# A two-layer attention kernel on one Trainium2 core: queries and keys turned dense and spread by DMA, half the transposes of TensorE

### What is the reference?

```python
h = _ln(x, ln1_g, ln1_b)
q = (h @ sa_wq + sa_bq).reshape(Bx, Lx, H, HD) * scale     # H = 16 heads of HD = 16
k = (h @ sa_wk + sa_bk).reshape(Bx, Lx, H, HD)
v = (h @ sa_wv + sa_bv).reshape(Bx, Lx, H, HD)
q = _apply_rope(q, cos[:Lx], sin[:Lx]);  k = _apply_rope(k, cos[:Lx], sin[:Lx])
a = _attn(q, k, v, causal=True).reshape(Bx, Lx, E)
x = x + (a @ sa_wo + sa_bo)
...   # the same with keys and values from the context y, not causal
h = _ln(x, ln3_g, ln3_b)
return x + (jax.nn.gelu(h @ fc1_w + fc1_b) @ fc2_w + fc2_b)
```

### What does the change do?

The sum of the rotated parts now stays dense: qkf holds q and k with 16 columns a head, 512 in all, so one tile's q and k are turned by four transposes (trqk_s), and four for cross attention (trqk_c). ACT copies the bank once to qkst. There the rows are head by head, 16 each. SP spreads them with two DMAs per attention to the even rows of the 32-row groups of qkt, which holds q and k. The odd rows are constants, written once before the loop by ten small DMAs: row 31 of k is ones, row 31 of q takes the maxima, rows 1, 3 and 5 hold the blocks that make attention causal. ACT rounds q from qkt (qr), POOL rounds k from it (kr). p2 reads qkt directly. The score matmuls of p1 now contract 31 rows.

The tile of values has 17 columns a head instead of 32, read 32 wide. All orders of steps are new, the lags grow (TensorE up to 11 slots behind, 7 before), rings are longer (cw 6, vaug_s 3, vaug_c 4, xres_c 4), and steps use other banks. Waits are dropped or added to suit.

```diff
-MX = HD + NF
+MX = 2 * HD - 1
+VW = HD + 1
...
-        qkz = sb("qkz", [P, 2 * H, 2 * HD])
-        qcz = sb("qcz", [P, H, 2 * HD])
-        kcz = sb("kcz", [P, H, 2 * HD])
...
+        qkf = {c: sb(f"qkf_{c}", [P, 2 * E]) for c in "sc"}
+        qkst = {c: sb(f"qkst_{c}", [P, G, P]) for c in "sc"}
+        qkt = {c: ring(f"qkt_{c}", [P, 2 * G, P], 2) for c in "sc"}
...
+            sp.wait_ge(st_zero, 1)
+            for c in "sc":
+                for b in range(2):
+                    sp.dma_start(qkt[c][b][MX:P:32, G:2 * G, :], d["c_ones"]).then_inc(ld_rows, 16)
+            for b in range(2):
+                for j in range(NF):
+                    sp.dma_start(qkt["s"][b][2 * j + 1:P:32, :, :], d["c_blocks"][j]).then_inc(ld_rows, 16)
...
+            def spread(c, t, landed):
+
+                for h in range(2):
+                    sp.dma_start(qkt[c][t % 2][0:P:2, h::2, :],
+                                 qkst[c][64 * h:64 * h + 64, :, :]).then_inc(landed[t % 2], 16)
...
-            def trq_s_(t):
-                if live(t):
-                    need(pe, s["kt_c"], done(t - 2))
-                    transposes(A0, qz["s"].rearrange("p h e -> p (h e)"), G).then_inc(s["trq_s"], 1)
...
+            def trqk_s_(t):
+                if live(t):
+                    need(pe, s["h3_lo"], done(t - 6))
+                    if t <= 5:
+                        need(pe, s["addqk"], done(t))
+                    transposes(A0, qkf["s"][:, :], G).then_inc(s["trqk_s"], 1)
+
+            def trqk_c_(t):
+                if live(t):
+                    need(pe, s["addkc"], done(t))
+                    need(pe, s["ftan"], done(t - 6))
+                    if t <= 3:
+                        need(pe, s["v_s"], done(t + 4))
+                    transposes(B0, qkf["c"][:, :], G).then_inc(s["trqk_c"], 1)
...
             def p1c_(t):
                 if live(t):
                     need(pe, s["kr_c"], done(t))
-                    heads(qt["c"], kr["c"], HD, True).then_inc(s["p1c"], 1)
+                    need(pe, s["qr_c"], done(t))
+                    heads(qt["c"], kr["c"], MX, True).then_inc(s["p1c"], 1)
...
             def trf_(t):
                 if live(t):
+                    need(pe, s["ot_s"], done(t + 7))
...
+                    transposes(B0, x3[t % R][:, :], KC).then_inc(s["trf"], 1)
...
+            def qr_c_(t):
+                if live(t):
+                    need(act, dqk_c[t % 2], 32 * (t // 2 + 1))
+                    copy(qt["c"][:, :, :], qkt["c"][t % 2][:, 0:G, :], s["qr_c"])
...
             def kr_c_(t):
                 if live(t):
-                    need(pool, s["kt_c"], done(t))
+                    need(pool, dqk_c[t % 2], 32 * (t // 2 + 1))
                     rounded("c", t)
```

More of the change, by code:

```diff
@@ L435, in pv_s_ @@
                 if live(t):
-                    need(pe, s["ot_c"], done(t - 2))
                     pv("s", t, B0)
@@ L460, in qc_ @@
                     need(pe, s["x2t_lo"], done(t))
-                    split3_k(B0[:, 0:E], (x2t_hi, x2t_lo), "cq").then_inc(s["qc"], 1)
-            def trq_c_(t):
-                if live(t):
-                    need(pe, s["ot_s"], done(t + 1))
-                    if t >= TILES - 1:
-                        need(pe, s["addqc"], done(t))
-                    transposes(B0, qcz[:, :, :].rearrange("p h e -> p (h e)"), G).then_inc(s["trq_c"], 1)
+                    split3_k(A1[:, 0:E], (x2t_hi, x2t_lo), "cq").then_inc(s["qc"], 1)
             def p1c_(t):
@@ L582, in kvc_ @@
                 if live(t):
-                    need(pe, s["ct_lo"], done(t))
-                    split3_k(A1[:, :], (ct_hi, ct_lo), "ckv").then_inc(s["kvc"], 1)
+                    need(pe, s["fexp"], done(t - 6))
+                    if t <= 5:
+                        need(pe, s["qks"], done(t + 3))
+                    split3_k(A0[:, :], (ct_hi, ct_lo), "ckv").then_inc(s["kvc"], 1)
             def vcw_(t):
                 if live(t):
-                    need(pe, s["tqk"], done(t + 3))
@@ L631, in _ @@
+                kvc_(u - 4)
+                p1s_(u - 2)
+            steps(slot, 11)
         @block.vector
@@ L638, in _ @@
                 dve.memset(z[c][:, :, :], 0.0)
-            for wide in (qkz, qcz, kcz):
-                last = dve.memset(wide[:, :, HD:2 * HD], 0.0)
+            for wide in (*qkt["s"], *qkt["c"]):
+                last = dve.memset(wide[:, :, :], 0.0)
             last.then_inc(st_zero, 1)
-            dve.wait_ge(st_zero, 1)
-            for c in "sc":
-                dve.memset(kz[c][:, :, MX:MX + 1], 1.0)
-            for j in range(NF):
-                dve.memset(qz["s"][32 * j:32 * j + 32, :, HD + j:HD + j + 1], 1.0)
-                for b in range(j + 1, G):
-                    dve.memset(kz["s"][32 * b:32 * b + 32, :, HD + j:HD + j + 1], AFTER)
             for v in (*vaug["s"], *vaug["c"]):
-                dve.memset(v[:, :, HD:2 * HD], 1.0)
+                dve.memset(v[:, :], 1.0)
             dve.memset(mhalf[:, :], -0.5)
@@ L802, in rinv_s_ @@
                 if live(t):
-                    need(dve, s["ot_s"], done(t))
+                    if t <= 6:
+                        need(dve, s["ot_s"], done(t))
                     inverse("s")
@@ L1007, in _ @@
+                frec_(u - 11)
+                max_s_(u - 3)
+                x2_(u - 7)
+                zt_s_(u - 3)
+                hla_(u - 8)
+                norm_s_(u - 4)
+                rotkc_(u - 5)
+                addqc_(u - 5)
+                addkc_(u - 5)
+                hlb_(u - 8)
+            steps(slot, 11)
         @block.scalar
@@ L1288, in shape_constants @@
         "c_ident": np.eye(P, dtype=f),
+        "c_ones": np.ones((G, G, P), f),
+        "c_blocks": np.stack([np.broadcast_to(np.stack([(p // 32 == j).astype(f)] * G + [np.where(p // 32 > j, AFTER, 0.0).astype(f)] * G),
+                                              (G, 2 * G, P)) for j in range(NF)]),
         "c_rope_c": np.concatenate([cos, cos], 1),
```

516 lines of the change are left out of this document (250 added, 266 removed).

### What did one profiled run look like?

How to read it: one execution, slowest core, us unless ns; L and a number is a source line. 1 busy time by engine, 2 the same in 40 slices (tenths; PEclk the granted TensorE clock), 3 DMA queues, 4 the chain that set the end, 5 groups by cost and what they waited for, 6 DMA issues and landing times.

```text
span 3208.1 us, 95131 instructions
## 1 busy us (share of the span) xinstructions
PE 3098.6 (97%) x39884; PEld 2640.9 (82%) x39884; DVE 2488.9 (78%) x5326; ACT 2214.6 (69%) x4737; POOL 1331.9 (42%) x2180
## 2 busy tenths in 40 slices
PE   3799999999999999999999999999999999999997
PEld 2678888888888888888888888888888888888886
DVE  3688788787777877877877887887887878778774
ACT  0367777777777777777777777777777777777775
POOL 0344444444444444444444444444444444444432
PEclk7799999999999999999999999999999999999999
DMA  3000000000000000000000000000000000000000
GB/s 87 22 15 26 24 24 26 24 27 23 23 27 24 22 27 24 22 27 24 22 27 24 22 27 24 22 27 24 24 26 24 27 23 24 27 24 22 27 17 13
DMA packets 103596, 81.50 MB, mean 25 GB/s; under 512 B 32384, under 2 KB 102912, under 8 KB 103168
## 3 DMA queue, kind: packets, MB, share of 16 engines
q1 hardware_dynamic: 103168, 75.41, 8.2%
HBM read 56.49 MB, written 16.78 MB: 23 GB/s over the span
## 4 chain that ended last, share of the span: by engine, by line
PE 79%; DVE 18%; issue 1%; ACT 1%; SPq 1%; DMA 0%; POOL 0%; POOLq 0%; DVEq 0%; ACTq 0%
PE sc L379 14%; PE A L353 7%; PE A L354 6%; PE A L355 6%; PE B L348 5%; PE C L353 5%; PE A L348 4%; PE B L430 4%; PE A L571 4%; PE C L355 4%; PE C L354 4%; PE B L441 3%; DVE rs_kc L724 3%; DVE ot_c L740 3%; DVE ot_s L740 3%; PE B L353 2%
## 5 line engine op out<-in xcount | busy, mean ns | idle before, releaser
L1181 POOL TENSOR_TENSOR kcf<-tkc,rope_c 128x256 f32<-128x256 f32 x128 | 107.4, 839 | 718.7 <-DVE tkc L718 718.7
L1019 ACT ACTIVATE pt_s<-sc 128x512 f32<-128x512 f32 x512 | 264.6, 603 | 88.0 <-PE sc L369 88.0
L353 PE MATMUL A<-h_hi,w_f_hi 128*128 128x256 f32 x1024 | 309.2, 302 | 8.6 <-ACT qtm_s L1012 0.8
L731 DVE TENSOR_REDUCE z_s<-sc 128x8 f32<-128x1024 f32 x256 | 301.7, 1221 | 11.4 <-PE sc L369 5.9
L731 DVE TENSOR_REDUCE z_c<-sc 128x8 f32<-128x1024 f32 x256 | 300.6, 1217 | 0.2
L354 PE MATMUL A<-h_lo,w_f_hi 128*128 128x256 f32 x1024 | 287.6, 281 | 0.0
L355 PE MATMUL A<-h_hi,w_f_lo 128*128 128x256 f32 x1024 | 287.4, 281 | 0.0
L1181 POOL TENSOR_TENSOR qkf<-tqk,rope_c 128x512 f32<-128x512 f32 x128 | 181.0, 1414 | 241.3 <-DVE tqk L715 241.3
L1019 ACT ACTIVATE pt_c<-sc 128x512 f32<-128x512 f32 x512 | 264.6, 603 | 21.7 <-PE sc L379 20.3
L1186 POOL TENSOR_TENSOR rstd<-bmv,eps_t 128x1 f32<-128x1 f32 x384 | 84.8, 221 | 449.0 <-DVE bmv L898 290.6
L718 DVE TENSOR_TENSOR cw<-A,bias_t 128x256 f32<-128x256 f32 x128 | 54.3, 425 | 265.2 <-PE A L578 258.4
(11 more groups left out here) (229 smaller groups left out, 10767.6 us busy)
## 6 DMA issues: line engine op xcount, KB each, us to landing
xt_f<-in_x_t SPq DMA_DIRECT2D x128, 128.0 KB, 2.3
rows_in<-in_x SPq DMA_DIRECT2D x128, 128.0 KB, 2.2
rows_in<-in_ctx_t SPq DMA_DIRECT2D x128, 128.0 KB, 2.2
out<-o_out SPq DMA_DIRECT2D x128, 128.0 KB, 1.7
qtm_s<-zt_s SPq DMA_DIRECT2D x512, 2.0 KB
qtm_c<-zt_c SPq DMA_DIRECT2D x512, 2.0 KB
pt_s<-in_L_xattn_fc_w SPq DMA_DIRECT2D x1, 1024.0 KB, 5.0
rows_in<-in_L_xattn_fc_w SPq DMA_DIRECT2D x1, 1024.0 KB, 5.7
```

The lines of the kernel that those rows point to most:

```text
L353: pe.matmul(out, a_hi, b_hi, start=first, stop=False, skip_group_check=True)
L731: dve.tensor_reduce(out, sc[:, 2 * h:2 * h + 2, :].rearrange("p r (g k) -> p r g k", g=G), AX_X, ALU.max, negate=True).then_inc(signal, 1)
L1019: act.activation(pt[c][:, r, :, :].rearrange("p g q -> p (g q)"), sc[:, r, :], ACT.Exp).then_inc(signal, 1)
L1181: pool.tensor_tensor(out[:, :].rearrange("p (h e) -> p h e", e=HD), t[:, :].rearrange("p (h e) -> p h e", e=HD), rope_c[:, :].unsqueeze(1) ...
```

### How long did it take before?

| | |
|---|---|
| time of three runs | 3207.03, 3208.08, 3211.53 us (median 3208.08) |
| the profiled execution | 3209.9 us, span of its instructions 3208.1 us |
| busy: PE, PEld | 3098.6 us (97%), 2640.9 us (82%) |
| busy: DVE, ACT, POOL | 2488.9 us (78%), 2214.6 us (69%), 1331.9 us (42%) |
| chain that ended last | PE 79%, DVE 18%, the rest 1% each or less |
| DMA | 81.50 MB, the issued ones 8.2% of 16 engines' span |

### What did the forecast say?

TensorE's instruction stream was taken as the bound. Per tile 1.15 us of transposes saved less 0.2 of waits, 128 x 0.95 = 122 us, with ends +22, took the profiled 3209.9 to 3110, adjusted to 3108 us; range 3066 to 3172.

### Faster or slower?

The kernel now needs 4.5% less time.

| | before | after |
|---|---|---|
| median of 4 runs, us | 3209.04 (3207.03 to 3211.53) | 3066.52 (3064.30 to 3066.98) |
| ratio, 95% interval | | 0.9554 (0.9538 to 0.9571) |
| span of the profiled run, us | 3208.1 | 3062.5 |
| period in the steady part, us | 23.96 | 22.71 |
| tile loop starts at, us | 76.9 | 80.95 |

The forecast was 3108 us with 3066 to 3172 around it: the sign and the mechanism came out, but the gain is 142.5 us where 100 were forecast, and the median lies at the low end of the range. The span shrank by 145.6 us. The period accounts for 128 x 1.25 = 160 us; the ends gave back 145.6 less that, 14 us (forecast 22).

What follows compares the result with a forecast made beforehand.

Steps and rivals of the forecast that it cites:

- Bound: TensorE's stream: TensorE's instruction stream sets the period, 23.96 us before; other engines' waits cost nothing unless TensorE waits.
- Transposes saved: On TensorE, eight of sixteen q and k transposes per tile go, saving 1.15 us, bounds 0.85 and 1.23.
- New waits: DVE-POOL collisions before trf, and waits like the present 0.16 us, cost 0.2 us a period, bounds 0 and 0.8.
- The sum: Net gain per tile 1.15 - 0.2 = 0.95 us, 122 us over 128 tiles; ends +22 us.
- Where the new waits would be: Signs of a wrong forecast: TensorE waiting at trf for ot_s or p1c for kr_c or qt_c; addqk or ct_lo doubled.
- Rival B: DVE ends last at trf, both POOL roundings colliding with it, costing 0.8 us a period: 3185 us, chance 0.11.
- Rival C: Spread transfers land late, after more than the slack allows; at 5 us landing the time is 3287 us, chance 0.05.
- The slack of the DMA's leg: Cross attention's route through the spread transfers and POOL's k rounding is ready 1.3 us before TensorE reaches p1c.
- Rivals D and E: D: transposes run serially at 275 ns each, 2948 us, chance 0.02. E: nothing moves, about 3205 us, chance 0.02.
- Rows 31 instead of 16 or 19: Score matmuls on TensorE contracting 31 rows instead of 19 and 16 cost 0, at most under 0.1 us.
- Set-up +4: Ten new constant loads on SP before the first weights delay the start by 4 us, range 0 to 6.
- fill and drain +18: Partial slots at each end grow from 7 to 11, adding 18 us, midway between 0 and 37.

Runs made afterwards that it cites:

- Experiment 8: The changed kernel with cross attention's q and k roundings reading the dense copy without waiting for the transfers, and POOL's k rounding waiting for DVE's q-k addition: 3008.01 us.
- experiment 1: The changed kernel with each of its two groups of four q and k transposes issued twice: 3142.34 us.
- experiment 2: The kernel before with two transposes instead of four in each of its four q and k groups, exponentials scaled to 0: 3147.36 us.
- experiment 3: Also called spread_off_route: the changed kernel with cross attention's q and k roundings reading the dense copy without waiting for the transfers, which still run: 3138.66 us.
- experiment 10: The changed kernel with the first score products contracting the head's 16 rows, not 31, exponentials scaled to 0: 3064.33 us.
- experiment 7: The changed kernel with ct_lo behind ot_s, cross attention's q-k copy between exponentials, and POOL's k rounding waiting for DVE's addition of tile t+4: 3025.34 us.

### Why was the prediction right in kind and wrong in size?

Experiment 8's floor splits the periods. The changed kernel holds 22.71 - 22.28 = 0.43 us of waits, and its own periods give the same: 50 collisions at 0.53 us and 35 late landings at 0.57, over 105. The kernel before, with eight transposes more, would have a floor of 22.28 + 0.87 = 23.15 us, if the rest of its stream costs the same, and so holds 23.96 - 23.15 = 0.81 us of waits. The gain of 1.25 us is 0.87 us of transposes and 0.38 us of waits that went. The split of the gain needs only the 0.87 us, which experiment 1 bears out (0.84); the 0.81 rests on the floor and on that assumption too. It fits the 0.7 us of waits with a name, and experiment 2 supports it from the other side: without the rest of the change the same 0.87 us gave 0.49.

- **Bound: TensorE's stream.** Right, before and after: busy 98.6%, clock 1.00.
- **Transposes saved, 1.15 us with bounds 0.85 and 1.23.** Mis-sized: 0.87 us, at the low bound. The step that failed is the sentence that the excess over 0.41 us "is a start-up after another bank or kind of matmul". Experiment 2 shows it to be waits of the next group, for ot_s and for DVE's addition into x, which stay when transposes go. What is left where nothing is late is small: 0.36 us for qkf_c's group, 0.49 for qkf_s's.
- **New waits, -0.2 us with bounds 0 and 0.8.** This is the step that failed and made the total wrong. It took the kernel before to wait 0.16 us a period, the time in which TensorE was not busy, so that new waits could only be added. In truth that kernel waited some 0.81 us, hidden under overlapping matmuls and in view only in the weight loads' waits, which were not read. The changed kernel waits 0.43, so the term should have been +0.38. I had no bound for a gain here: the prediction's rule "waits like the 0.16 of now" set one end at 0, and that end was false.
- **The sum.** 0.95 us against 1.25: the two errors, -0.28 and +0.58, partly cancel. 128 x 0.30 = 38 us is the whole miss of the period; the ends' 8 us do the rest.
- **Where the new waits would be.** Both places were named, "TensorE waiting at trf for ot_s or at p1c for kr_c", though at the first it is h_lo, one DVE instruction earlier, that is missed most. But they were named as signs that the prediction would be wrong, as was ct_lo "at double their time". All three came, and the time was shorter than forecast all the same: what they cost is less than what the kernel before had waited. The price of a collision was taken as 0.54 us from the earlier trace rows; measured are 1.26 - 0.42 = 0.84 us on ct_lo and 1.53 - 0.68 = 0.85 us on the addition. The Trainium skill, "SBUF — State Buffer", section "Summary: rules for kernel authors", says that when DVE has two SBUF inputs and GpSimd reads SBUF, the second to issue is blocked until the first ends. The traces agree, nearly: ct_lo, started 0.11 us after kr_c, ends 0.28 us after it, and the addition in spread_off_route, started 0.33 us after, lasts to 0.55 us after it. In both cases kr_c had 0.98 us to go, and 0.84 and 0.85 of it were lost.
- **Rival B (DVE decides, both roundings hit).** Not this case, but its mechanism is that of experiment 3, where every period pays: 3139 us. In the changed kernel the DMA's latency keeps kr_c behind the addition and only ct_lo is hit, in half of the periods. There a collision lengthens its period by 0.53 us; in experiment 3, where the addition is hit in every period, it is 23.34 - 22.28 = 1.06 us.
- **Rival C (the spread lands late).** The kind was right and the size small. The page of the changed kernel gives medians from issue to landing:

```profile
qkt_s<-qkst_s SPq DMA_DIRECT2D x256, 128.0 KB, 2.5
qkt_c<-qkst_c SPq DMA_DIRECT2D x256, 128.0 KB, 2.6
```

  The median is 0.3 us above a load's 2.3. But 49 of the 256 of cross attention take over 3.2 us, up to 4.44. TensorE's weight loads then idle up to 1.3 us, 1.1 more than the 0.2 of every period, so of a landing 1.9 us above the median about 0.8 us is absorbed; and where the landing is in time, kr_c ends 0.7 to 0.8 us before p1c starts. The slack of the DMA's leg is 0.7 to 0.8 us, not 1.3.
- **Rivals D and E.** Out. Transposes are spaced 0.109 us, not 275 ns.
- **Rows 31 instead of 16 or 19: 0.** Right (experiment 10).
- **Set-up +4, fill and drain +18.** The set-up was +4.0 (80.95 - 76.92), 2.6 of it the loads. From the loop's start, 3062.5 - 80.95 - 128 x 22.71 = 74.7 us are outside full periods where before it was 64.3: +10.4.

### What carries over to other kernels?

Read TensorE's waits on its weight loads, and its share of the chain that ended last, before you trust its busy row: what overlapping matmuls cover is still lost time, and a change of order can win it. Sort the periods by what went wrong in each: those in which nothing did give the floor. When starts in a timeline are unevenly spaced for the same work, take the excess for a wait until an experiment shows otherwise. Where DVE and POOL both work on SBUF near the path's end, put a wait between them on purpose: it was worth 19 us in experiment 7 and 131 in experiment 8.

### What did the runs show of the hardware that I had not expected?

- A shorter route made the kernel slower (experiment 3, +72 us), because latency had kept two engines off each other. The loser pays nearly all that is left of the other's instruction (0.84 and 0.85 of 0.98 us): an addition of 128x512 goes from 0.68 to 1.53 us, a subtraction of 128x256 from 0.42 to 1.26. In experiment 3 POOL's rounding itself goes from 1.04 to 1.31; DVE's xt_lo, started beside it, kept its 0.38.
- The late landings come with instruction fetches. Every one of the 49 over 3.2 us has a packet of 16 KB of the instruction queues (about 1.1 us on a DMA engine) in flight. So have 112 of the other 207, which makes it less telling; but with such a packet the mean is 3.06 us and without 2.55, and none of the 95 without takes over 2.84. The DMA view of a late case, with two instruction packets, and of a timely one, with none:

```profile
q8 instruction: 1, 0.02, 1.0%
q14 instruction: 1, 0.01, 0.5%
issues: line engine op xcount, KB each, median us to landing
qkt_c<-qkst_c SPq DMA_DIRECT2D x2, 128.0 KB, 3.4
```

```profile
q1 hardware_dynamic: 675, 0.39, 35.5%
issues: line engine op xcount, KB each, median us to landing
qkt_c<-qkst_c SPq DMA_DIRECT2D x2, 128.0 KB, 2.5
```

  No late landing is without such a packet in the trace, but no run took the fetches away, so that they are the cause is not shown. Experiment 7 only made the route early enough for either.
